# The opening's loop in another order, and a group's places counted by TensorE over all its subtiles

## What was changed

The loop over k of VectorE ends at k = 8 and its rest is written out in another order. In the loop `modulated` comes behind `scan` and `moments_of_mixed`, `place` and `choose` ahead of `scan`; they come an iteration later (CHOOSE 6, PLACE 7). The key's argument and weighted value of tile 0 move from k = 3 to k = 2; attention of tile 0 from k = 3 to k = 4, modulation of tile 0 from k = 4 to k = 5. ScalarE and TensorE follow. GpSimd issues 4 and 4 scatters ahead of the roots of residual tiles 6 and 7 (before: 3 + 1, 3 and 4 ahead of those of tiles 5, 6 and 7), and the other 24 behind them (before 21). TensorE forms a token's place over all 4 subtiles of a group in PSUM: 6 matmuls a group in place of 3, 5 of them up to 64 columns wide in place of 16. VectorE's prefix sums (`earlier`) and the sum `within` go.

```diff
     GROUPS = ((0, 2), (2, 2), (4, 2), (6, 2))
...
     LAST = [t + n - 1 for t, n in GROUPS]
-    CHOOSE, PLACE = 5, 6
+    CHOOSE, PLACE = 6, 7
     ROUND_TO_P = float(3 * 2 ** 22 * P)
-    AHEAD_OF_ROOTS, BETWEEN_ROOTS = {8: 3, 9: 3, 10: 4}, {8: 1}
+    AHEAD_OF_ROOTS, BETWEEN_ROOTS = {9: 4, 10: 4}, {}
     END = J + 5
...
     AHEAD, BACK = 6, 4
...
     m.slots(["best"], [GT, 8], 2)
...
     m.slots(["lead", "lead_th"], [GT], 2)
-    m.slots(["member", "position", "later", "earlier", "within"], [GT, E], 2)
+    m.slots(["member", "position", "later"], [GT, E], 2)
     m.slots(["picked"], [2 * GT, E], 2)
...
     for name in ("ones", "before"):
...
     iota_in, ready, scattered, loaded, raw_in, zeroed = (sem(f"front_{n}") for n in (
...
     counts = signal("counts")
+    counted.per_turn = 2
     numbers, numbers_turned, tabled = (sem(f"front_{n}") for n in ("numbers", "numbers_turned", "table"))
...
     c_in, ident_in, small, weights_in, c_tanh, gate_tanh, exps, silu, picked, w0_ready, out_scaled = (sem(n) for n in (
...
     def MIXED(j): return bank[0 if j in APART else 2]
...
     def AT(b): return bank[5 if b == 0 else 1][:, 0:D]
+    def PS(g): return bank[5][:, D:D + wide(g) * E] if g == 0 else bank[0][:, 0:wide(g) * E]
+    def CNT(g): return bank[5][:, D + GT * E:D + (GT + 1) * E] if g == 0 else bank[0][:, GT * E:(GT + 1) * E]
     def wide(g): return GROUPS[g][1] * B
...
     def LG(g): return of_group(bank[7], g)
-    PS, CNT, TAB = bank[5][:, D:D + E], bank[5][:, D + E:D + 2 * E], bank[7][0:2, 384:384 + P]
+    TAB = bank[7][0:2, 384:384 + P]
     def over_tiles(ap, n=GT): return ap.unsqueeze(1).to_broadcast([P, n, E])
...
     def chosen(k, g): return lay0["chosen"][:, k, GROUPS[g][0] * B:GROUPS[g][0] * B + wide(g), :]
...
         for name in ("limit", "offset"):
...
         nc.gpsimd.memset(m["numbers"][:], 0.0)
-        for s in range(2):
-            nc.gpsimd.memset(m["earlier"][s][:], 0.0)
         nc.gpsimd.memset(m["base"][0][:], 0.0).then_inc(ready, 1)
...
         pool.wait_ge(ready, 3)
...
         def choose(g):
...
             best, index = (m[x][s][:, 0:n] for x in ("best", "index"))
-            member, earlier = m["member"][s][:, 0:n], m["earlier"][s][:, 0:n]
+            member = m["member"][s][:, 0:n]
             v.wait_ge(logits.sem, logits.now(LAST[g]))
...
             for i in range(n):
...
             step(nc.vector.tensor_tensor(both_chosen(g), m["iota"][:].unsqueeze(1).unsqueeze(1).to_broadcast([P, 2, n, E]),
...
             step(nc.vector.tensor_tensor(member, chosen(0, g), chosen(1, g), ALU.add))
+            v.sem_inc(counted.sem, 1)
             step(nc.vector.tensor_reduce(m["group_sum"][s][:], member.rearrange("p n e -> p e n"), AX.X, ALU.add))
...
             nc.vector.tensor_tensor(m["base"][1 - s][:], m["base"][s][:], m["group_sum"][s][:], ALU.add).then_inc(counted.sem, 1)
-            step(nc.vector.tensor_copy(earlier[:, 1:n], member[:, 0:n - 1]))
-            for i in range(2, n):
-                step(nc.vector.tensor_tensor(earlier[:, i], earlier[:, i], earlier[:, i - 1], ALU.add))
 
...
             v.wait_ge(counts.sem, counts.now(g))
-            step(nc.vector.tensor_scalar(m["pages"][:], CNT, (P - 1) / 2, ROUND_TO_P, ALU.add, ALU.add))
+            step(nc.vector.tensor_scalar(m["pages"][:], CNT(g), (P - 1) / 2, ROUND_TO_P, ALU.add, ALU.add))
             nc.vector.tensor_scalar(limit[1 - s][:], m["pages"][:], ROUND_TO_P, None, ALU.subtract)
...
             step(nc.vector.scalar_tensor_tensor(m["grown"][:], m["pages"][:], ROUND_TO_P, limit[s][:], ALU.subtract, ALU.subtract))
...
             value = lay0["slot_value"][:, :, GROUPS[g][0] * B:GROUPS[g][0] * B + n]
...
             v.wait_ge(position.sem, position.now(g))
-            within = m["within"][s][:, 0:n]
-            step(nc.vector.tensor_tensor(within, m["earlier"][s][:, 0:n], over_tiles(PS, n), ALU.add))
-            v.sem_inc(position_in.sem, 1)
+            within = of_group(PS(g), g)
             nc.vector.tensor_tensor(where, within, over_tiles(m["offset"][s][:], n), ALU.add)
             step(nc.vector.tensor_tensor(later, within, over_tiles(m["limit"][s][:], n), ALU.is_ge))
+            v.sem_inc(position_in.sem, 1)
             step(nc.vector.tensor_tensor(later, later, over_tiles(m["further"][:], n), ALU.mult))
...
             both_of = m["picked"][s][:, 0:2 * n].rearrange("p (k n) e -> p k n e", k=2)
...
         input_weights()
...
         moments_of_x(2)
-        for k in range(END + 1):
-            if 0 <= k - 3 < J:
+        for k in range(J + 1):
+            if H2 <= k:
                 key_argument(k - 3)
                 weighted_value(k - 3)
-            if 0 <= k - 4 < J:
-                modulated(k - 4)
             if k == 3:
                 finish_rows(0)
-            if 0 <= k - 3 < J:
+            if k - PLACE in LAST:
+                place(LAST.index(k - PLACE))
+            if k - CHOOSE in LAST:
+                choose(LAST.index(k - CHOOSE))
+            if 0 <= k - 3:
                 scan(k - 3)
-            if 0 <= k - 1 < J:
+            if 0 <= k - 1:
                 moments_of_mixed(k - 1)
...
                 normalized(3)
+                key_argument(0)
+                weighted_value(0)
             if k == 3:
                 output_weights()
-            if 0 <= k - 3 < J:
+            if k == H2:
+                add_attention(0)
+                constants()
+                add_attention(1)
+            if k == H2 + 1:
+                modulated(0)
+            if H2 < k < J:
+                modulated(k - 4)
                 add_attention(k - 3)
-            if k == H2:
-                constants()
-            if k - PLACE in LAST:
-                place(LAST.index(k - PLACE))
-            if k - CHOOSE in LAST:
-                choose(LAST.index(k - CHOOSE))
+        add_attention(J - 3)
+        key_argument(J - 2)
+        modulated(J - 4)
+        weighted_value(J - 2)
+        modulated(J - 3)
+        scan(J - 2)
+        choose(1)
+        key_argument(J - 1)
+        add_attention(J - 2)
+        weighted_value(J - 1)
+        place(1)
+        scan(J - 1)
+        modulated(J - 2)
+        add_attention(J - 1)
+        choose(2)
+        modulated(J - 1)
+        place(2)
+        choose(3)
+        place(3)
         make_table()
...
         columns(1)
...
         nc.scalar.activation(m["gate_th"][:], m["gate_bc"][:], ACT.Tanh, scale=0.5).then_inc(gate_tanh, 1)
...
         nc.scalar.activation(lay0["decay"][:], m["dec_raw"][:], ACT.Exp).then_inc(exps, 1)
-        for k in range(END + 1):
-            if 0 <= k - 3 < J:
+        for k in range(J + 1):
+            if 1 <= k - 3 < J:
                 key_tanh(k - 3)
                 key_exp(k - 3)
+            if k == H2 + 1:
+                turned_h(0)
             if k == 0:
                 features(0)
+            if k == H2:
+                keep_wide(range(B, 2 * B))
             if 0 <= k - 2 < J:
                 mixed_features(k - 2)
+            if k == 2:
+                key_tanh(0)
+                key_exp(0)
             if k in (1, 2, 3):
...
                 keep_wide(range(0, B))
-            if 0 <= k - 4 < J:
+            if H2 + 1 < k < J:
                 turned_h(k - 4)
+            if k == H2 + 1:
+                turned_h(1)
             if 0 <= k - 1 < J:
...
                 copy_rows(0, (k - 1,))
-            if k == 3:
-                keep_wide(range(B, 2 * B))
             if k - CHOOSE in LAST:
                 lead_of(LAST.index(k - CHOOSE))
+        key_tanh(J - 2)
+        key_exp(J - 2)
+        turned_h(J - 4)
+        mixed_features(J - 1)
+        key_tanh(J - 1)
+        turned_h(J - 3)
+        lead_of(1)
+        key_exp(J - 1)
+        turned_h(J - 2)
+        lead_of(2)
+        turned_h(J - 1)
+        lead_of(3)
         copy_rows(1)
...
         def expert_features(i):
...
             s = g % 2
...
                 pe.wait_ge(ready, 4)
+                pe.wait_ge(attn_used.sem, attn_used.now(LAST[0] + CHOOSE - 3))
             else:
                 pe.wait_ge(position_in.sem, position_in.now(g - 1))
-            pe.wait_ge(counted.sem, counted.now(g))
-            nc.tensor.matmul(PS, m["before"][:], m["group_sum"][s][:], start=True, stop=False)
-            nc.tensor.matmul(PS, m["ones"][:], m["base"][s][:], start=False, stop=True).then_inc(position.sem, 1)
-            nc.tensor.matmul(CNT, m["ones"][:], m["base"][1 - s][:], start=True, stop=True).then_inc(counts.sem, 1)
+            pe.wait_ge(counted.sem, counted.now(g, 0))
+            n = wide(g)
+            members = flat(m["member"][s][:, 0:n])
+            nc.tensor.matmul(PS(g), m["before"][:], members, start=True, stop=False, skip_group_check=True)
+            for d in range(1, n):
+                nc.tensor.matmul(PS(g)[:, d * E:n * E], m["ones"][:], members[:, 0:(n - d) * E], start=False, stop=False, skip_group_check=True)
```

(29 more changed lines are left out.)

## The program it belongs to

```python
x_shift = jnp.einsum('btd,ed->bte', x_cat, W_shift) * g + x * (1.0 - g)
x_norm = (x_shift - mu) * jax.lax.rsqrt(var + LN_EPS) * ln_gamma + ln_beta
k = jnp.einsum('btd,sd->bts', x_norm, W_key)
v = jnp.einsum('btd,sd->bts', x_norm, W_value)
wkv = jnp.exp(-u * jax.nn.sigmoid(k)) * v
state = state * w + wkv_t            # a scan over t
output = jnp.einsum('bts,ds->btd', states, W_output)
...
x = x + ga * output
h = _layernorm(x, axis=-1) * (1 + cb) + sb
scores = jnp.einsum('btd,de->bte', h, router_w)
routing_weights, routing_idx = jax.lax.top_k(softmax(scores), 2)
# each expert: silu(h @ gate) * (h @ up) @ down, for its tokens
```

## Baseline

| what | value |
|---|---|
| time, median of 3 runs | 615.64 us (612.9 to 616.12) |
| the profiled execution's own time | 614.86 us |
| its span | 612.9 us |
| TensorE / VectorE / ScalarE / GpSimd busy | 90% / 62% / 43% / 47% |
| scatters (line 499), 32 | 31.9 us busy, 996 ns each |
| last scatter begins, on GpSimd | 136.21 us |
| modulated norm of tile 7 on VectorE (lines 647 and 652) | 111.22 to 113.05 us |
| VectorE on group 2: choosing, modulation of tile 7, row numbers (lines 663 to 713) | 108.20 to about 116.5 us |

### Profiler output for the unedited kernel

The page is one execution under the profiler, slowest core; times in us unless marked ns, Lnnn a source line. Parts: engine busy times, 40 slices in busy tenths (PEclk is TensorE's granted clock), DMA queues, the critical chain, the costliest instruction groups (busy, mean ns, idle before and its releaser), DMA issues.

```text
span 612.9 us, 10047 instructions
## 1 busy us (share of the span) xinstructions
PE 551.0 (90%) x3360; PEld 468.7 (76%) x3360; DVE 381.6 (62%) x1058; ACT 261.5 (43%) x609; POOL 288.5 (47%) x353
## 2 busy tenths in 40 slices
PE   2879867547999999999999999989999999999996
PEld 2657756416878878888888888868888888888885
DVE  3647886732453656887887887645566686565532
ACT  1463331104766655455455444534444343333331
POOL 1312263670004768889889574424334334334322
PEclk9998986566999999999999999989999999999998
DMA  8959811224677641311221211011010200010011
GB/s 244 268 149 313 271 44 52 78 99 125 167 212 204 186 142 38 87 56 33 87 50 29 59 44 17 1 35 27 18 26 6 44 0 2 1 35 9 27 36 34
DMA packets 81234, 51.39 MB, mean 84 GB/s; under 512 B 52384, under 2 KB 77216, under 8 KB 81056
## 3 DMA queue, kind: packets, MB, share of 16 engines
q1 hardware_dynamic: 76496, 41.59, 24.9%
q0 software_dynamic: 3072, 8.39, 4.5%
q10 hardware_dynamic: 1616, 0.78, 0.8%
HBM read 32.12 MB, written 18.61 MB: 83 GB/s over the span
## 4 chain that ended last, share of the span: by engine, by line
PE 74%; DVE 11%; issue 5%; ACT 4%; POOL 3%; DMA 1%; ACTq 1%; POOLq 0%; DVEq 0%; SPq 0%
PE bank L109 44%; PE bank L1111 6%; PE bank L2066 5%; PE bank L1124 3%; PE bank L2063 3%; POOL slot_in L499 2%; PE bank L2052 2%; PE bank L1099 2%; PE bank L2019 2%; PE bank L973 1%; PE bank L1539 1%; PE bank L2044 1%; PE bank L1118 1%; PE bank L1105 1%; DVE front_centred L647 1%
## 5 line engine op out<-in xcount | busy, mean ns | idle before, releaser
L1334 POOL TENSOR_TENSOR mlp_h_lo<-mlp_hid,mlp_h_hi 128x512 fp32r<-128x512 f32 (+1 forms) x48 | 63.9, 1331 | 127.0 <-ACT mlp_h_hi L1507 127.0
L1671 POOL DMA_INDIRECT ret_y<-slot_out,slot x32 | 33.0, 1032 | 59.2 <-DMA slot_out<-front_yout 51.4
L1507 ACT CAST mlp_h_hi<-mlp_hid 128x512 fp32r<-128x512 f32 (+1 forms) x48 | 29.8, 620 | 47.7 <-DVE mlp_hid L1408 27.4
L1410 DVE SCALAR_TENSOR_TENSOR mlp_hid<-bank,mlp_s_in,mlp_sil 128x512 f32<-128x512 f32 (+1 forms) x24 | 18.0, 752 | 42.4 <-ACT mlp_sil L1499 42.4
L1111 PE MATMUL bank<-w_exp,front_e_f 128*128 x188 | 41.9, 347 | 0.2
L773 DVE TENSOR_TENSOR front_e_hid<-front_e_silu,bank 128x96 f32<-128x96 f32 x47 | 11.9, 254 | 48.0 <-ACT front_e_silu L896 46.8
L499 POOL DMA_INDIRECT slot_in<-front_h,slot x32 | 31.9, 996 | 13.9 <-issue 8.6
L109 PE MATMUL bank<-w_qkvg_hi,ret_f_hi 128*128 128x512 f32 x96 | 38.2, 398 | 0.0
L1408 DVE TENSOR_TENSOR mlp_hid<-mlp_sil,bank 128x512 f32<-128x512 f32 (+1 forms) x24 | 16.5, 687 | 34.7 <-ACT mlp_sil L1499 34.6
L109 PE MATMUL bank<-w_qkvg_hi,ret_f_lo 128*128 128x512 f32 x96 | 37.5, 391 | 0.0
L109 PE MATMUL bank<-w_qkvg_lo,ret_f_hi 128*128 128x512 f32 x96 | 37.4, 389 | 0.0
(11 more groups left out here) (279 smaller groups left out, 1686.4 us busy)
## 6 DMA issues: line engine op xcount, KB each, us to landing
slot_in<-front_zeros SPq DMA_DIRECT2D x1, 6016.0 KB, 20.4
front_xin<-slot_in SPq DMA_DIRECT2D x47, 128.0 KB, 2.5
slot_out<-front_yout SPq DMA_DIRECT2D x47, 128.0 KB, 2.1
ret_rope<-in_rope SPq DMA_DIRECT2D x8, 512.0 KB
x<-in_x SPq DMA_DIRECT2D x8, 256.0 KB, 8.3
out<-x SPq DMA_DIRECT2D x8, 256.0 KB, 2.3
w_exp<-in_w_gate SPq DMA_DIRECT2D x8, 192.0 KB, 4.2
w_exp<-in_w_up SPq DMA_DIRECT2D x8, 192.0 KB, 4.3
```

Source lines behind the costliest of these rows:

```text
L1334: nc.gpsimd.tensor_tensor(m["h"][1][part, j, :], m["hid"][g % 2][part, :], f32(m["h"][0][part, j, :]), ALU.subtract).then_inc(h_lo.sem, 1)
L1410: nc.vector.scalar_tensor_tensor(hid, up, m["s_in"][part, 1, j:j + 1], sil, ALU.mult, ALU.mult).then_inc(prod.sem, 1)
L1507: nc.scalar.copy(m["h"][0][hidden(j), j, :], m["hid"][g % 2][hidden(j), :]).then_inc(h_hi.sem, 1)
L1671: nc.gpsimd.indirect_dma_start(y_of(t)[:, k, b, :], None, slot_out[0:passed.pages_by(t) * P, :], bass.IndirectOffsetOnAxis(ap=keep["slot"] ...
```

## Timing with the edit

Change in run time: +1.4%.

The changed kernel takes 624.28 us (median of 4 runs, 623.76 to 624.73) against 615.88 us before (median of 4): 1.0141 times, 95% interval 1.0101 to 1.0182. It is slower by 8.4 us; the forecast was 612.0 us and its range ended at 616.5.

A forecast was written before the change was run, and what follows sets the result against it. It took a chain through VectorE and GpSimd to the last scatter as the bound: root near 103.2 us plus 24 scatters (30.4 us) ends at 133.6 against 137.2, gaining about 3.6 us, so 612.0 us, range 607.0 to 616.5.

The forecast's parts named there:

- the chain runs through VectorE and GpSimd: Ahead of the expert stage: its first page waits for the last scatter, beginning at 136.21 us before; TensorE doesn't bound this.
- the new order puts other work behind each scan: VectorE ahead of group 2's row numbers: idle times of 3.29, 1.33 and 0.89 us, 5.5 us together, go nearly wholly.
- the modulated norm of tile 0: VectorE: tile 0's modulation moves into the part where VectorE is full, a cost of 1.8 us against the savings.
- the prefix sums go: VectorE: prefix sums, a copy and the sum behind them go three times, about 0.95 us a group, 2.9 us saved.
- the wider counts cost 0.7 us of wait in group 2: TensorE: three more products precede group 2's count, about 0.43 us each; about 0.7 us of wait set against the savings.
- group 2's row numbers come 6 us earlier: VectorE: net of savings and costs, row numbers come near 110.5 us; GpSimd's last root also about 6 us earlier, near 103.2.
- the prediction's sum: GpSimd: last root near 103.2 us plus 24 scatters, 30.4 us, ends the last scatter at 133.6 us, against 137.2.
- 24 scatters and not 21 stand behind the last root: GpSimd: 24 scatters, not 21, follow the last root at 1.27 us each, 30.4 us in all.
- The other side: VectorE's waits only move, root stays at 109.4 us, scatters end 2.6 us later: 618.2 us; slower overall given 0.10.
- the forecast gain: Whole kernel: about 3.6 us from an earlier last scatter, to 612.0 us; 0.52 for faster by over 0.5%.

## Looking back

### Why the prediction was wrong

**Main cause.** The change lost 8.4 us in its order, not in its counting: with the old counting put back into the new order the kernel took 623.37 us, with the new counting alone in the old order 615.98 us, against 614.84 us before. In iteration 5 TensorE's queue holds the attention product of tile 2 and the key and value products of tile 3 behind the turning of h of tile 0 and its router, and h of tile 0 is written by VectorE only later in that iteration. TensorE stands idle 3.23 us for it. VectorE then waits 3.22 us for the attention product, and 2.59 us for a key tanh, which on ScalarE stands behind a copy that waits for the same late TensorE queue. With turning and router moved behind the attention, key and value products the kernel took 619.33 us, 5.0 us less by the medians (3.1 us by the ratios to the kernel before), and the last scatter of GpSimd, which the expert stage waits for, began 5.1 us earlier. The rest is mostly the scatters: 24 in place of 21 stood behind the last root, GpSimd's reciprocal root for residual tile 7; with 21 the last scatter began 2.0 us earlier and the kernel took 621.1 us. With these repairs, and the key and value products moved ahead of a waiting router in iteration 9 too, the last scatter began 0.64 us behind that of the kernel before, and not 8.64 us. The lower clock is part of what this order costs: at 59 to 66 us TensorE ran at 1.2 GHz, where the attention product of tile 2 took 1.23 us, and 0.70 us with the queue repaired. By an estimate from the rows some 2.8 us of the 5.1 at the last scatter are the clock's; no run separates the two.

Point by point:

- That the chain runs through VectorE and GpSimd and ends at the last scatter: it did. 8.64 us are there at the last scatter, 8.74 us at the first page of the expert stage, 9.6 us in the span.
- That the new order puts other work behind each scan, so that 5.5 us of idle time of VectorE go nearly wholly (3.29 and 1.33 us for attention products, 0.89 us for a key tanh). This is the step that failed. It counted only VectorE's own order. The two waits for attention did go; the one for the key tanh grew to 2.59 us, and others of 3.22 and 4.26 us came. TensorE's and ScalarE's queues were reordered too and were not followed: for each product, what stands ahead of it and which engine that waits for. The Trainium skill states the rule behind it in "PSUM — Partial Sum Buffer", section "Engine vs sequencer instructions": the queues of ScalarE and VectorE are strict first in, first out, and TensorE's matmuls start and complete in program order. This case's trace agrees: the attention product had its input at 56.6 us and began at 62.90.
- That the modulated norm of tile 0, 1.8 us, moves into the part where VectorE is full: right. In the changed kernel two modulated norms of 1.8 us stand between the scans of tiles 2 and 3, and one before.
- That the prefix sums go, 0.95 us a group, and the wider counts cost 0.7 us of wait in group 2. Right in sign in the new order: the last root came 1.3 us earlier with the new counting than with the old. The wait was mis-sized: three more products at the 0.43 us that the prediction gives for each are 1.3 us, not 0.7, and 1.54 us were measured. In the old order the gain turned round, with the root 2.5 us later, because there the counts stand ahead of an attention product that VectorE waits for.
- That group 2's row numbers come 6 us earlier, near 110.5 us, and the last root near 103.2 us. The row numbers came at 123.0 us, and the root ended at 115.09 us, 11.9 us off. That is the whole miss: 24 scatters from there end where the prediction's sum puts them.
- That 24 scatters and not 21 stand behind the last root: right, and the price of 1.27 us each was right in the timeline, 3.8 us for three, less 1.15 us of wait that went.
- The other side was seen and priced too low. There VectorE's waits only move, the last root stays at 109.4 us and the time is 618.2 us. The waits moved and grew, and the root went 5.7 us later.

Was the forecast gain there at all? In part. In iteration 9 the key and value products of tile 7 stand on TensorE behind a router that waits for VectorE's choice. With them moved ahead nothing was won, 623.59 us, as the exponential of the same key stood on ScalarE behind a copy that waited for TensorE. With both places cleared, iteration 5 repaired and 21 scatters behind the last root, that root came at 107.18 us and the last scatter 1.7 us ahead of the kernel before; the time was 614.03 us against 616.08, a ratio with an interval of 0.9936 to 1.0013, so no gain is shown in the times. The waits for the counts (1.54 us for group 2) were not tried.

### What to carry to other kernels

When a change reorders a pipeline, follow each product through the queue that issues it: what stands ahead of it there, and which engine does that wait for. A chain that comes back to its own engine (VectorE waits for a product that stands behind one that waits for VectorE) can cost more than the order saves; here one such place cost 5.1 us at the last scatter, the slower clock behind it included. Clearing one queue can leave the same wait standing in the next: in iteration 9 the repair on TensorE alone won nothing, and the one on ScalarE with it brought the last root 2.25 us forward. And count what is left to do behind the last wait on the slowest server, here GpSimd's 1.27 us a scatter: work done in its idle time ahead of that wait is free, work behind it is paid. Three scatters moved ahead brought the last one 2.0 us forward and not 3.8, as GpSimd then waited 1.81 us for row numbers.

### What the runs showed of the hardware

The loss by a stall on TensorE is larger than its idle time. In the changed kernel it stood idle 1.89 us, did one product of 0.33 us, and stood idle 3.23 us, to 59.29 us. The granted clock fell within the second idle time (0.77 at 57 to 58 us, 0.50 in the next microsecond), was 0.50 from 59 to 66 us, 0.55 in the next 2 us and full from 68 us. The products behind the stall ran at about half speed (turning h of a tile 1.11 us, and 0.66 us at the full clock). With the queue of iteration 5 repaired, the second idle time went and the first stayed, 1.87 us. The clock still fell, but for a shorter time: the granted clock was 0.61 at 56 to 59 us, 0.82 in the next 3 us and full from 62 us on. A scatter of 128 rows on GpSimd kept its price: 0.96 us in 20 to 25 of its 32 rows in each of the nine traces (the others up to 1.47 us), and 0.30 us until the next.
